# First batch's state sums on the matrix engine, and other slots for the scans of the first two batches

### Which function is being tuned?

```python
# 1. selective scan (I = 256 channels, N = 16 states)
u   = silu(conv(x @ in_proj_hs.T));  gate = silu(x @ in_proj_gate.T)
dt, Bm, Cm = x_proj(u) split, RMS-normalised;  dt = softplus(dt @ dt_proj.T + b)
h[t, n] = exp(dt * A[n]) * h[t-1, n] + dt * u * Bm[n]        # one scan per state n
y = (sum over n of h[:, n] * Cm[n] + u * D) * gate
x = layernorm(x + y @ out_proj.T)
# 2. cross attention of 8 heads on 1024 context rows shared by all batches
x = layernorm(x + softmax(q @ k.T) @ v @ Wout + bout)
# 3. top-2 of 8 experts
x = layernorm(x + experts(x))
```

### Which lines change?

For the first batch alone, scans go alternately to the PSUM tiles `state` and `fb`. The product with `C` of state n-1 is issued behind scan n, and is written to the SBUF tile `p_t`. TensorE adds it there into the PSUM tile `gb` by a product with the identity, and adds the skip term last; `y` reads `gb`. The step sizes `dt` and `dtu` of the first batch are made on VectorE in place of GpSimd. The load of identity, keys and `w1` has its own semaphore, and the weight work that stood between two iterations goes into slots 2 to 4 of iteration -2 (the low query weights into slot 6 of iteration -1). The second batch has tables of its own: one state in each of four slots (-1, 7), (0, 0), (0, 1) and, with state 0, (-1, 6), and then three in each of the slots 2 to 5 of iteration 0. Before, the slots from (-1, 6) to (0, 5) had 1, 3, 1, 3, 2, 3, 1 and 2.

```diff
 DECAYS = [(5, None, None), (6, 7, 8), (9, 10, None), (11, 12, 13), (14, None, None), (15, None, None), (None, 0, 1), (2, 3, 4)]
+SECOND_SCANS = {(-1, 6): (None, None, 0), (-1, 7): (1, None, None), (0, 0): (2, None, None), (0, 1): (3, None, None), (0, 2): (4, 5, 6), (0, 3): (7, 8, 9), (0, 4): (10, 11, 12), (0, 5): (13, 14, 15)}
+
+SECOND_DECAYS = {(-1, 6): (None, 0, 1), (-1, 7): (2, None, None), (0, 0): (3, None, None), (0, 1): (4, None, None), (0, 2): (5, 6, 7), (0, 3): (8, 9, 10), (0, 4): (11, 12, 13), (0, 5): (14, 15, None)}
...
+
+
+def scans_at(i, h):
+
+    return SECOND_SCANS.get((i, h), SCANS[h]) if isinstance(i, int) else SCANS[h]
+
+
+def decays_at(i, h):
+
+    return SECOND_DECAYS.get((i, h), DECAYS[h]) if isinstance(i, int) else DECAYS[h]
+
+
+def first_added(h):
+
+    return [n - 1 for n in SCANS[(h - 1) % HEADS] if n] + [N - 1] * (h == FIRST)
 
 
...
+
+        def hc_first(n):
+
+            return p_t[:, n % KT, :, :]
...
         ]
+        key_loads = [(ident[:, :], d["ident"]), (ctx_t[:, :], d["ctx_t"]), (w1[:, :], d["w1"])]
         other_loads = [
-            (ident[:, :], d["ident"]), (ctx_t[:, :], d["ctx_t"]), (wq_t[:, :, :], d["wq_t"]), (wk_t[:, :, :], d["wk_t"]),
+            (wq_t[:, :, :], d["wq_t"]), (wk_t[:, :, :], d["wk_t"]),
             (wv_t[:, :, :], d["wv_t"]), (wo[:, :, :], d["wo"]), (out_w[:, :, :], d["out_w"]),
             (bout[:, 0, :], d["bout"].partition_broadcast(128)), (bout[:, 1, :], d["bout"].partition_broadcast(128)),
             (router_w[:, :], d["router_w"]), (earlier[:, :, :, :], d["earlier"].partition_broadcast(128)),
-            (w1[:, :], d["w1"]), (w2[:, :, :], d["w2"]),
+            (w2[:, :, :], d["w2"]),
         ]
-        FRONT, OTHERS = 16 * len(front_loads), 16 * len(other_loads)
+        FRONT, KEYS_IN, OTHERS = 16 * len(front_loads), 16 * len(key_loads), 16 * len(other_loads)
         CONSTS = 6
...
 
             def fold():
+                pe.wait_ge(keys_loaded, KEYS_IN)
                 pe.wait_ge(others_loaded, OTHERS)
 
                 for h in range(HEADS):
...
                     m = mm(half[0:CD, 128 * (h % 4):128 * (h % 4) + 128], wv_t[:, h, :], vals[:, 0, h, :], start=True, stop=True)
                     if h % 4 == 3:
                         m.then_inc(fold_full, 1)
-                pe.wait_ge(fold_set, 4)
+
+            def folded():
                 pe.wait_ge(consts_set, CONSTS)
                 pe.wait_ge(key_hi_set, 1)
                 pe.wait_ge(ident_r_set, 1)
 
+            def first_sum(n):
+
+                pe.wait_ge(hc_ready, n + 1)
+                mm(gb[:, :], ident[:, :], hc_first(n).rearrange("p c t -> p (c t)"), start=n == 0, stop=False).then_inc(ysum_done, 1)
+
+            def first_skip():
+
+                pe.wait_ge(skip_ready, 1)
+                mm(gb[:, :], ident[:, :], ysum[:, :, :].rearrange("p c t -> p (c t)"), start=False, stop=True).then_inc(first_summed, 1)
+
             def first_values(k):
 
                 kt, half = k // 2, k % 2
+                if k == 0:
+                    pe.wait_ge(fold_set, 4)
                 if k >= 2:
                     pe.wait_ge(vals_set, k - 1)
...
                         m.then_inc(mb_full, 1)
+                    if at(i, -2) and h == 4:
+                        fold()
+                    if at(i, 0) and h == 0:
+                        folded()
+                    if at(i, -2) and h == 7 or at(i, -1) and h <= FIRST:
+                        for n in first_added(h):
+                            first_sum(n)
+                        if h == FIRST:
+                            first_skip()
                     if at(i, -1) and h < FIRST:
                         for k in value_parts(h):
...
-            def fold():
-                act.wait_ge(others_loaded, OTHERS)
+            def high_keys():
                 fn(key_hi[0:CD, :], ctx_t[:, :], ACT.Copy).then_inc(key_hi_set, 1)
                 fn(ident_r[:, :], ident[:, :], ACT.Copy).then_inc(ident_r_set, 1)
+
+            def high_experts():
+                act.wait_ge(keys_loaded, KEYS_IN)
+                fn(w1_hi[:, :], w1[:, :], ACT.Copy).then_inc(w1_hi_set, 1)
+
+            def fold():
                 for f in range(2):
...
                         fn(sg[:, :, :], sg[:, :, :], ACT.Exp).then_inc(sg_ready, 1)
+                        if at(jf, 0):
+                            high_experts()
                     if valid(jf) and h == 4:
                         if due(past := jf):
...
                         fn(rms[:, :], rms[:, :], ACT.Exp, scale=-0.5).then_inc(rms_ready, 1)
+                        if at(jf, 0):
+                            high_keys()
                     if valid(jf) and h == 1:
                         act.wait_ge(conv_done, 2 * K * (jf + 1))
...
-                        if valid(jd) and DECAYS[h][k] is not None:
-                            drive(jd, DECAYS[h][k])
+                        if valid(jd) and decays_at(i, h)[k] is not None:
+                            drive(jd, decays_at(i, h)[k])
 
                     drive_part(0)
-                    if valid(jf) and h == 5:
+                    if valid(jf) and h == 5 and not at(jf, 0):
                         pool.wait_ge(step_w_ready, jf + 1)
                         tt(step_w[:, :, :], step_e[:, :, :], step_w[:, :, :], ALU.subtract).then_inc(step_r_ready, 1)
                     if valid(i) and h == 4:
...
                         tt(q_lo[0:CD, nh, :], q_all[:, nh % 2, :], q_hi[0:CD, nh, :].bitcast(F32), ALU.subtract).then_inc(q_lo_ready, 1)
                     if valid(jx) and h == 3:
                         low_x2(jx)
+                    if at(i, -2) and h == 3:
+                        low_experts()
                     if valid(jf) and h == 7:
                         pool.wait_ge(gs_ready, jf + 1)
                         if due(past := jf):
...
                         tt(dtu[:, :, :], dt[:, :, :], u[:, :, :], ALU.mult).then_inc(dtu_ready, 1)
-                    if valid(jd) and h == 6:
+                    if valid(jd) and h == 6 and not at(jd, 0) or at(i, -1) and h == 1:
                         start_sum(jd)
...
 
-            def low_weights():
-                pool.wait_ge(others_loaded, OTHERS)
+            def low_experts():
+                pool.wait_ge(keys_loaded, KEYS_IN)
                 pool.wait_ge(w1_hi_set, 1)
                 tt(w1_lo[:, :], w1[:, :], w1_hi[:, :].bitcast(F32), ALU.subtract).then_inc(w1_lo_set, 1)
 
...
 
-            def low_weights():
-                shifted_weights()
+            def low_queries():
                 dve.wait_ge(wqk_hi_set, 1)
                 v.tensor_tensor(wqk_lo[:, :, :], wqk[:, :, :], wqk_hi[:, :, :].bitcast(F32), ALU.subtract).then_inc(wqk_lo_set, 1)
-                dve.wait_ge(others_loaded, OTHERS)
+
+            def low_keys():
                 dve.wait_ge(key_hi_set, 1)
                 v.tensor_tensor(key_lo[0:CD, :], ctx_t[:, :], key_hi[0:CD, :].bitcast(F32), ALU.subtract).then_inc(key_lo_set, 1)
+
+            def key_pairs():
+                dve.wait_ge(keys_loaded, KEYS_IN)
                 v.tensor_tensor(key_sum[:, :], ctx_t[:, 0:KEYS // 2], ctx_t[:, KEYS // 2:KEYS], ALU.add).then_inc(key_pairs_set, 1)
                 v.tensor_tensor(key_gap[:, :], ctx_t[:, 0:KEYS // 2], ctx_t[:, KEYS // 2:KEYS], ALU.subtract).then_inc(key_pairs_set, 1)
...
+            def first_steps():
+                dve.wait_ge(step_w_ready, 1)
+                v.tensor_tensor(step_w[:, :, :], step_e[:, :, :], step_w[:, :, :], ALU.subtract).then_inc(step_r_ready, 1)
+                dve.wait_ge(step_r_ready, 1)
+                v.tensor_tensor(dt[:, :, :], step_s[:, :, :], step_w[:, :, :], ALU.add).then_inc(dt_ready, 1)
+                dve.wait_ge(dt_ready, 1)
+                dve.wait_ge(u_ready, 1)
+                v.tensor_tensor(dtu[:, :, :], dt[:, :, :], u[:, :, :], ALU.mult).then_inc(dtu_ready, 1)
+
             def scan(js, n):
 
                 dve.wait_ge(da_ready, N * js + n + 1)
                 dve.wait_ge(db_ready, N * js + n + 1)
-                if due(past := N * js + n):
+                if at(js, 0):
+                    if n >= 2:
+                        dve.wait_ge(hc_ready, n - 1)
+                elif due(past := N * js + n):
                     dve.wait_ge(ysum_done, past)
-                v.tensor_tensor_scan(state[:, :], da[:, n % RING].rearrange("p c t -> p (c t)"),
+                v.tensor_tensor_scan((fb if at(js, 0) and n % 2 else state)[:, :], da[:, n % RING].rearrange("p c t -> p (c t)"),
                                      db[:, n % RING].rearrange("p c t -> p (c t)"), 0.0, ALU.mult, ALU.add).then_inc(scan_done, 1)
 
             def read_out(js, n):
 
                 dve.wait_ge(bc_loaded[n // 4], 32 * (js + 1))
                 dve.wait_ge(scan_done, N * js + n + 1)
-                states = state[:, :].rearrange("p (c t) -> p c t", c=CT)
```

(62 more changed lines are left out.)

### What did one profiled run look like?

The page is one execution under the profiler, slowest core; times in us unless marked ns, Lnnn a source line. Parts: engine busy times, 40 slices in busy tenths (PEclk is TensorE's granted clock), DMA queues, the critical chain, the costliest instruction groups (busy, mean ns, idle before and its releaser), DMA issues.

```text
span 1401.8 us, 28031 instructions
## 1 busy us (share of the span) xinstructions
PE 1302.3 (93%) x8288; PEld 1116.3 (80%) x8288; DVE 1213.2 (87%) x2925; ACT 1017.9 (73%) x2282; POOL 626.2 (45%) x517
## 2 busy tenths in 40 slices
PE   4455999999999999999999999999999999999996
PEld 2223888889898888889898888989888888888885
DVE  3989799999999999999999999999999999895333
ACT  4455778788778788787878788787877887775542
POOL 2454544544454544554555535444545534540100
PEclk9665999999999999999999999999999999999997
DMA  5122111220212111211212111221112111110000
GB/s 187 38 91 67 55 45 62 69 66 31 73 61 71 61 37 65 67 65 38 64 60 71 61 41 61 67 65 50 62 50 71 61 39 61 65 35 1 5 1 8
DMA packets 32843, 78.83 MB, mean 56 GB/s; under 512 B 3824, under 2 KB 15408, under 8 KB 32784
## 3 DMA queue, kind: packets, MB, share of 16 engines
q1 hardware_dynamic: 32336, 77.90, 16.8%
q10 hardware_dynamic: 448, 0.20, 0.1%
HBM read 75.46 MB, written 2.62 MB: 56 GB/s over the span
## 4 chain that ended last, share of the span: by engine, by line
PE 74%; DVE 16%; issue 6%; ACT 2%; DMA 1%; DVEq 0%; POOL 0%; SPq 0%; ACTq 0%; POOLq 0%
PE gb L452 27%; PE st L437 7%; PE st L438 7%; PE st L439 7%; DVE state L974 5%; PE gaps L466 5%; PE fb L507 4%; PE sums L476 4%; DVE state L982 3%; DVE ysum L988 2%; DVE vz L1025 2%; PE mb L636 1%; PE fb L492 1%; PE gaps L518 1%; PE sums L526 1%
## 5 line engine op out<-in xcount | busy, mean ns | idle before, releaser
L452 PE MATMUL gb<-vals,p_t 128*128 128x128 f32 x4096 | 525.3, 276 | 2.8 <-DVE acc L1086 2.4
L452 PEld LDWEIGHTS gb<-vals,p_t 128*128 128x128 f32 x4096 | 503.0, 192 | 28.6 <-issue 12.3
L863 POOL TENSOR_TENSOR db<-dtu,b_all 128x512 f32<-128x512 f32 x256 | 357.9, 1411 | 74.0 <-DVE state L974 63.5
L974 DVE TENSOR_TENSOR_SCAN state<-da,db 128x512 f32<-128x512 f32 x256 | 335.1, 1309 | 13.0 <-POOL db L863 4.1
L679 ACT ACTIVATE p_t<-st 128x512 f32<-128x512 f32 x512 | 301.9, 591 | 35.0 <-PE st L439 34.2
L888 POOL TENSOR_TENSOR q_lo<-q_all,q_hi 96x256 fp32r<-96x256 f32 x128 | 109.0, 852 | 360.6 <-ACT q_all L766 360.6
L437 PE MATMUL st<-q_hi,key_hi 97*128 97x512 f32 x512 | 230.8, 451 | 9.3 <-ACT p_t L679 9.3
L688 ACT ACTIVATE da<-dt,a_neg 128x256 f32<-128x256 f32 (+1 forms) x512 | 229.5, 500 | 1.4 <-POOL dt L901 1.2
L718 ACT ACTIVATE w<-gaps 128x512 f32<-128x512 f32 x256 | 152.8, 597 | 78.4 <-PE gaps L466 78.4
L438 PE MATMUL st<-q_lo,key_hi 97*128 97x512 f32 x512 | 203.3, 397 | 0.0
L439 PE MATMUL st<-q_hi,key_lo 97*128 97x512 f32 x512 | 202.3, 395 | 0.0
(11 more groups left out here) (147 smaller groups left out, 1897.4 us busy)
## 6 DMA issues: line engine op xcount, KB each, us to landing
b_all<-bc_rows SPq DMA_DIRECT2D x64, 512.0 KB, 3.6
c_all<-bc_rows SPq DMA_DIRECT2D x64, 512.0 KB, 4.9
x_t<-in_x_t SPq DMA_DIRECT2D x16, 128.0 KB, 2.0
x_tok<-in_x SPq DMA_DIRECT2D x16, 128.0 KB, 4.6
out<-out_tok SPq DMA_DIRECT2D x16, 128.0 KB, 1.8
w<-in_w SPq DMA_DIRECT2D x2, 512.0 KB, 9.4
p_t<-in_wq_t SPq DMA_DIRECT2D x1, 512.0 KB, 6.1
p_t<-in_wo SPq DMA_DIRECT2D x1, 512.0 KB, 7.5
```

What stands on the lines that cost most here:

```text
L452: m = mm(gb[:, k:k + H], p_t[:, kt, a, 128 * qt:128 * qt + 128], vals[:, kt, 2 * (h // 2) + a, :], start=kt == 0 and k == 0, stop=kt == KT ...
L863: tt(db[:, n % RING], dtu[:, :, :], b_all[:, n % HALF:n % HALF + 1, :].to_broadcast([128, CT, L]), ALU.mult).then_inc(db_ready, 1)
L974: v.tensor_tensor_scan(state[:, :], da[:, n % RING].rearrange("p c t -> p (c t)"), db[:, n % RING].rearrange("p c t -> p (c t)"), 0.0, ALU ...
```

### How long did it take before?

| | |
|---|---|
| time, median of 3 (range) | 1405.41 us (1403.82 to 1406.41) |
| the profiled execution: time, span | 1403.55 us, 1401.8 us |
| TensorE, weight load, VectorE, ScalarE, GpSimd busy | 93%, 80%, 87%, 73%, 45% |
| chain of work that ended last | TensorE 74%, VectorE 16% |
| first scan of the first batch begins | 31.97 us |
| `y` of the first batch, of the second, begins | 98.66 us, 172.75 us |
| GpSimd's product `db`, mean of 256 | 1411 ns |

### What was expected?

VectorE was taken to set the opening, before TensorE is the limit throughout. 16 us gained at the first batch's `y`, plus 9 from relieved slots, minus 4 from overfilled ones, made 21 us: 1384 us, range 1373 to 1396.

### Did it help?

New time over old: 1.0404, so slower.

The changed kernel takes 1462.34 us (median of 4, 1456.22 to 1464.92) where the kernel before takes 1404.91 us. The ratio is 1.0404, with a 95% interval of 1.0380 to 1.0427: 57 us slower, where 21 us faster was forecast. The profiled execution has a span of 1454.4 us beside 1401.8 us. Four parts of its page follow: busy time by engine, the two queues that fetch instructions, and the chain that ended last.

What follows compares the result with a forecast made beforehand.

Steps and rivals of the forecast that it cites:

- what the opening gains, the later iterations keep: First 176 us, before TensorE is the limit throughout: time gained there stays gained in later iterations, 21 us in sum.
- strongest way to a slower kernel: TensorE's in-order waits block front stage and values at half clock; overfilled slots cost 15 us: 1411 us; chance of slower 0.03.
- One state of the first batch at 1.85 us instead of 3.0: First batch's scan chain up to `xn`: without the sum, product behind another state's scan, 12 states give 14 us.
- 17 to 19 us gained at `xn`: Opening up to `xn` at 81.17 us: 14 us from 12 states, some 5 from weight work moved into idle time.
- 1 to 3 us lost between `xn` and `y` of the first batch: Behind `xn`, 17 us to `y`: sums in TensorE's order, 0.75 us each at full clock, leave 16 us gained at `y`.
- The second batch's scans moved out of full slots into later ones, at +9 and -4 us: Four states (12 us) leave slots from 104 to 138 us, returning 8 to 9; 10.5 us more overfill the next four, costing 4.

### Why was the prediction wrong?

The forecast was 1384 us, from 1373 to 1396, with 3% for slower; the measured time is 1462 us. The prediction summed what the change does to the opening and took the rest of the run as unchanged.

**The step that failed is "what the opening gains, the later iterations keep".** The main cause of the slowdown is instruction fetch of VectorE in the program's loop, which comes behind the opening and which the change does not touch. The change removes 14 instructions net from VectorE's program ahead of the loop. The loop of 328 instructions then starts just ahead of a boundary of the 128-instruction pieces in which the program is fetched, and touches four of them instead of three. At each of the nine jumps back VectorE stands still for about 6.6 us (59.5 us in nine gaps ahead of the first scan, released by nothing that the profile shows, and in each gap two fetches of its program begin), the fetch queue brings five pieces in each iteration instead of none, and the period goes from 78.55 to 86.03 us: 67.4 us in all. With 14 instructions without work put back ahead of the loop, nothing else changed, the fetches and the gaps vanish, the period is 78.55 us, and the kernel takes 1393.2 us instead of 1462.3, 0.7% less than before the change (ratio 0.9930). The reverse holds too: the kernel before with 50 such instructions takes 1455.3 us, with 40 it takes 1404.5 (one execution each). The prediction's "strongest way to a slower kernel", a blocked front stage and overfilled slots for 1411 us, was not what happened: the first batch's `y`, the gated result of its scans, came 14.0 us earlier.

The Trainium skill, "Runtime: NRT & Kernel Launch", section "Instruction fetch mechanics", says that the sequencer fetches the program sequentially through a small buffer, 32 KiB on most engines, and that a taken branch to a page no longer in it stalls for the fetch. The trace agrees with the stall (6.74 us at the jump at 502 us) and with its cause. It differs in the size of a piece: this page of the Trainium skill has blocks of 16 KiB or 256 instructions, two of them held. VectorE's packets here have 8192 bytes and come 128 instructions apart, and a loop that touches three of them ran without a fetch behind its first pass; the measurement decides.

**One state of the first batch at 1.85 us instead of 3.0, and 17 to 19 us gained at `xn` (the normalised projections of the second batch): right mechanism, too large.** Without the sum, and with the product behind another scan, a state took about 2.2 us, since most scans took 1.4 to 1.5 us and more where 1.23 was taken, and VectorE waited for ScalarE's `rms` for 1.6 us ahead of `xn`. `xn` came 14.3 us earlier. Twelve states at 0.8 us less each are 9.6 us of that, an estimate, where 14 were forecast; what the moved weight work gave was not measured alone.

**1 to 3 us lost between `xn` and `y` of the first batch, through the sums in TensorE's order: too much, and the price was misread.** The stretch went from 17.5 to 17.8 us, a loss of 0.3, so 14.0 us were gained at `y` instead of 16. A timeline row of 7.48 us with ten matmuls was read as ten products of 0.75 us at full clock. It is five, at a mean granted clock of 0.61: the kernel issues 16 of these products and the trace has 32 records of them, two for each. A sum of the changed kernel took about 1.1 us. So a single sum cost more than forecast and the stretch still lost less. The granted clock from the first scan to 99 us was 0.84 of full speed instead of 0.65, with TensorE busy 46 of 67 us instead of 31, and it was 1.00 from 67 to 85 us, where the prediction reckoned with half clock as well as full; how much the higher clock hid was not measured apart.

**The second batch's scans moved out of full slots into later ones, at +9 and -4 us: both off, and the sum with them.** The relief measured 5.0 us, with 0.9 us more ahead of that stretch, and the overfilled slots cost 7.0. With these scans put back into their old slots, and the 14 instructions in place, the kernel took 1393.85 us beside 1393.2. The relieved stretch had 6.2 us less work of VectorE (40.0 to 33.8) where 12 were reckoned. The overfilled slots were taken to have 8.6 us of VectorE idle, read from 138 to 176 us. Most of that lay ahead of them: in the kernel before, VectorE is idle only 2.1 us from 152.8 to 172.7 us. With 7.8 us more work (17.4 to 25.2), the stretch became 7.0 us longer.

So the opening is worth 13.6 us at the end of the first pass of the loop in the profiled execution of the changed kernel, 15.9 in that with the 14 instructions put back, and 10.7 us by the medians once the loop is back in its place (1403.9 to 1393.2), instead of 21.

### What carries over to other kernels?

An edit ahead of a loop can slow the loop without touching it. Where a loop suddenly takes longer by the same amount in each iteration, look at the first operations behind the jump for a gap put down to issue, and at the instruction fetches of the trace inside the loop. Before a change to an unrolled opening is judged, count the instructions ahead of the loop for each engine, or move the loop with a few instructions without work and time both. Gains of an opening are to be added up only after the period of the loop has been compared.

### What did the runs show of the hardware?

- VectorE's program comes in packets of 8192 bytes, 128 instructions apart. A loop of 328 instructions that touched three such blocks ran with no fetch behind its first pass, where it began about 11 and 51 instructions behind a boundary. Where it began about 61 or about 125 behind one it touched four, and five packets were fetched in every iteration. A buffer of four blocks in which the next one is fetched ahead would do this; that is argued from the counts, not shown.
- One such jump cost 7.5 us where the loop began 3 instructions ahead of a boundary, with two fetches begun inside VectorE's gap, and 5.8 us where it began some 67 ahead, with one. In the first case the first three fetches behind a jump began 2.4 to 2.7 us apart.
- A stall of VectorE reached the other engines in each iteration (TensorE waited up to 5.6 us for `acc` behind a jump): TensorE fell from 494 to 463 busy us in 500, and the mean of its granted clock there from 1.00 to 0.96.
